# A gated expert layer: the first batch's rows turned by DMA inside stage one, its logits one tile later, gates by DMA

### What does this kernel compute?

```
x = x + tanh(g_xattn) * moe1(layernorm(x))     # x: (4, 512, 512) fp32
x = x + tanh(g_ffn)   * moe2(layernorm(x))

moe1: 4 experts, each token's expert from its id; Wg = Wu = Wd = ctx[e] (512 x 512)
      z = h @ ctx[e].T;  y = (silu(z) * z) @ ctx[e]
moe2: per batch of 512 tokens, gate_logits = mean over tokens of h @ gate_W.T (6 experts),
      the 2 best experts with renormalised softmax weights, each
      gelu(h @ W1[e] + b1[e]) @ W2[e] + b2[e]   (W1: 512 x 352, W2: 352 x 512)
```

### Which lines change?

- The first batch's `h2` is no longer transposed on TensorE (16 transposes in tile 14). ScalarE parts its four blocks into words after tiles 13 and 14, SyncE turns them by DMA, GpSimd joins blocks 0, 1 and 2, ScalarE joins block 3. The high parts and the low parts then come from SBUF, and later.
- The logits of batch 0 are made in tile 17 instead of 16, and the experts are chosen at the end of tile 17's steps on VectorE.
- Low parts of `h2T` and of the first weights are made after the last tile's steps, in another order.
- The two gate values are spread to all partitions by DMA (issued behind two other loads) and not by a product with ones; tanh waits for that DMA.
- TensorE's second group of warm-up work is 22 products of ones (bf16) instead of 10 transposes of the identity.
- In batch 0 of stage two VectorE weighs the second expert's first chunk before it chooses the next experts.

```diff
-    WARM = (30, 10, 9, 5)
+    WARM = (30, 22, 9, 5)
...
+        words_0 = nc.alloc_sbuf_tensor_at("words_0", [P, TT, 2, D], U16, offset=weights + 4 * WN * 4)
+        words_T_0 = nc.alloc_sbuf_tensor_at("words_T_0", [P, TT, 2 * KD, P], U16, offset=weights + 2 * WN * 4)
+        joined_0 = at("joined_0", [P, KD * S], FP32, place[3])
...
 SyncE
-            turn_row_words(range(EARLY + TURNED, TILES))
+            def turn_early_words(ts):
+                for t in ts:
+                    sp.wait_ge(early_words_made, t + 1)
+                    sp.dma_start_transpose(words_T_0[:, t], words_0[:, t].rearrange("p g d -> p (g d)")).then_inc(early_turned[t], 16)
+
+            turn_row_words(range(EARLY + TURNED, PREP + 5))
+            turn_early_words([0, 1])
+            turn_row_words([PREP + 5])
+            turn_early_words([2, 3])
+            turn_row_words([PREP + 6])
...
 GpSimd
+            def join_early(t):
+                pool.wait_ge(early_turned[t], 16)
+                to = joined_0[:, :].bitcast(U16).rearrange("p (k s g) -> p g k s", k=KD, g=2)
+                for g in range(2):
+                    pool.tensor_copy(to[:, g, :, t * P:(t + 1) * P], words_T_0[:, t, g * KD:(g + 1) * KD]).then_inc(early_joined, 1)
...
+                if j == PREP + 1:
+                    join_early(2)
                 scatter(j, j % RING)
...
                     gather(j + RING - 1, (j - 1) % RING)
+                if j == PREP:
+                    join_early(0)
+                    join_early(1)
...
 VectorE
             def row_step(j, between=None, ahead_of_up=None):
...
+                if ahead_of_up:
+                    ahead_of_up()
                 up(j)
...
             for j in range(PREP, TILES):
-                row_step(j, {PREP + 4: lambda: sum_gates(0), PREP + 5: lambda: choose(0)}.get(j))
+                if j == PREP + 5:
+                    row_step(j, lambda: sum_gates(0), lambda: scale_logits(0))
+                    choose(0)
+                    ffn_h_low(0, None, [0])
+                else:
+                    row_step(j)
...
-                if j == TILES - 1:
-                    split_low(0, 0, 0)
-                if PREP + 3 <= j:
-                    ffn_h_low(0, o_ps, [j - PREP - 3])
-                if j == PREP + 4:
-                    scale_logits(0)
-                if j == TILES - 1:
-                    split_low(0, 0, 1)
+            split_low(0, 0, 0)
+            ffn_h_low(0, None, [1])
+            split_low(0, 0, 1)
             a_low(TILES - 1, hT_ps, hT_hi, hT_lo)
+            ffn_h_low(0, None, [2])
             residual(TILES - 2)
+            ffn_h_low(0, None, [3])
             residual(TILES - 1, aT_ps)
             split_low(0, 0, 2)
...
                 else:
+                    weigh(b, 1, 0)
                     choose(b + 1)
-                    weigh(b, 1, 0)
                     fold(b)
...
 ScalarE
-            sc.dma_start(gates_in[:, 0:1], g_xattn.rearrange("(o n) -> o n", o=1)).then_inc(gates_here, 16)
-            sc.dma_start(gates_in[:, 1:2], g_ffn.rearrange("(o n) -> o n", o=1)).then_inc(gates_here, 16)
             sc.dma_start(gw_rows[:, :], gate_w).then_inc(gw_here, 16)
             sc.dma_start(b1_rows[:, MA:MA + F2], b1).then_inc(gw_here, 16)
+            sc.dma_start(gates_in[:, 0:1], g_xattn.partition_broadcast(P)).then_inc(gates_here, 16)
+            sc.dma_start(gates_in[:, 1:2], g_ffn.partition_broadcast(P)).then_inc(gates_here, 16)
...
-            sc.wait_ge(tanh_in, 1)
-            sc.activation(tg[:, :], z_ps[:, 0:2], ACT.Tanh).then_inc(tg_done, 1)
+            sc.wait_ge(gates_here, 32)
+            sc.activation(tg[:, :], gates_in[:, :], ACT.Tanh).then_inc(tg_done, 1)
...
+            def part_early_words(ts):
+                for t in ts:
+                    sc.wait_ge(h2_ready, t + 1)
+                    sc.activation(words_0[:, t], h2[:, t * D:(t + 1) * D].bitcast(U16).rearrange("p (d g) -> p g d", g=2),
+                                  ACT.Copy).then_inc(early_words_made, 1)
+            def join_last_early():
+                sc.wait_ge(early_turned[TT - 1], 16)
+                to = joined_0[:, :].bitcast(U16).rearrange("p (k s g) -> p g k s", k=KD, g=2)
+                sc.activation(to[:, :, :, (TT - 1) * P:TT * P], words_T_0[:, TT - 1].rearrange("p (g k) s -> p g k s", g=2),
+                              ACT.Copy).then_inc(last_early_joined, 1)
+            def early_high(ks):
+                sc.wait_ge(early_joined, 2 * (TT - 1))
+                sc.wait_ge(last_early_joined, 1)
+                ffn_h_high(0, None, ks)
             for j in range(PREP, TILES):
+                tile_step(j, (lambda: early_high([0])) if j == PREP + 4 else None)
+                if j == PREP + 1:
+                    part_early_words([0, 1])
+                if j == PREP + 2:
+                    part_early_words([2, 3])
                 if j == PREP + 3:
-                    tile_step(j, lambda: ffn_h_high(0, o_ps, [2]))
-                    ffn_h_high(0, o_ps, [3])
-                else:
-                    tile_step(j)
-                if j == PREP + 2:
-                    ffn_h_high(0, o_ps, [0, 1])
+                    join_last_early()
+                if j == PREP + 4:
+                    early_high([1, 2, 3])
...
 TensorE
-            spread_gates()
-            warm_up(WARM[1])
+            for _ in range(WARM[1]):
+                pe.matmul(o_ps[3][:, 0:P], ones_h[:, :], ones_h[:, :], start=True, stop=True)
...
-                if j == PREP + 4:
+                if j == PREP + 5:
                     logits(0)
                 if j + 1 < TILES:
-                    if j == PREP + 2:
-                        transpose_first_h2()
                     second_product(j - 1, e_before)
```

More of the change, by code:

```diff
@@ L201, in by_dma, with joined_of @@
             return 1 < b < B
+        def joined_of(b):
+            return joined[b % 2] if b else joined_0
         def rest_of(tensor, start, stop):
@@ L299, in flamingo_kernel @@
         get_rows = sb("get_rows", [P, TILES], U32)
-        gates_in = sb("gates_in", [1, 2])
+        gates_in = sb("gates_in", [P, 2])
         tg = sb("tg", [P, 2])
@@ L340, in flamingo_kernel @@
         first_rows_done, first_routed = sem("first_rows_done"), sem("first_routed")
-        routed, tanh_in, tg_done = sem("routed"), sem("tanh_in"), sem("tg_done")
+        routed, tg_done = sem("routed"), sem("tg_done")
         gwT_done, gwT_copied = sem("gwT_done"), sem("gwT_copied")
@@ L370, in flamingo_kernel @@
         words_turned = [sem(f"words_turned{t}") for t in range(TT)]
+        early_words_made, early_joined = sem("early_words_made"), sem("early_joined")
+        early_turned = [sem(f"early_turned{t}") for t in range(TT)]
+        last_early_joined = sem("last_early_joined")
         tiles_landed, warmed = sem("tiles_landed"), sem("warmed")
@@ L853, in _, with row_step @@
             ctx_low(15)
-            def row_step(j, between=None):
+            def row_step(j, between=None, ahead_of_up=None):
                 add(j - 2, y_ps)
@@ L902, in ffn_normalise @@
             def ffn_normalise(b, ts=range(TT)):
-                at_least(dve, h2T_done, KD * min(b, 2))
+                if b > 0:
+                    dve.wait_ge(early_words_made, TT)
+                at_least(dve, h2T_done, KD if b > 1 else 0)
                 at_least(dve, words_made, TT * (b - 2))
@@ L913, in ffn_h_low @@
                     hi, lo = h2T_of(b, k)
-                    turned = joined[b % 2][:, k * S:(k + 1) * S] if by_dma(b) else banks[k % len(banks)][:, :]
+                    turned = banks[k % len(banks)][:, :] if b == 1 else joined_of(b)[:, k * S:(k + 1) * S]
                     dve.tensor_tensor(lo, turned, hi.bitcast(FP32), ALU.subtract).then_inc(h2T_lo_done, 1)
@@ L1169, in ffn_h_high @@
                 for k in ks:
-                    if by_dma(b):
-                        turned = joined[b % 2][:, k * S:(k + 1) * S]
+                    if b != 1:
+                        turned = joined_of(b)[:, k * S:(k + 1) * S]
                     else:
-                        sc.wait_ge(h2T_done, KD * b + k + 1)
+                        sc.wait_ge(h2T_done, k + 1)
                         turned = banks[k % len(banks)][:, :]
@@ L1305, in _ @@
             pe.matmul(hT_ps[:, 2 * E:3 * E], ones_h[:, :], rowcnt[:, :], start=True, stop=True).then_inc(counts_done, 1)
-            def spread_gates():
-                pe.wait_ge(gates_here, 32)
-                pe.matmul(z_ps[:, 0:2], ones[0:1, :], gates_in[0:1, :], start=True, stop=True).then_inc(tanh_in, 1)
             def turn_small_tables():
@@ L1477, in transpose_h2 @@
                         last = pe.transpose(t_ps[k % 2][:, t * P:(t + 1) * P],
[L1478 to L1486, removed]
                                             h2[:, t * D + k * P:t * D + (k + 1) * P], ident[:, :])
```

### What does the profiler show before the change?

One profiled execution on the slowest core, in us unless ns is written; L12 is line 12 of the kernel. 1 busy time (PEld: TensorE's weight loads), 2 busy tenths in 40 slices (PEclk: granted clock), 3 DMA queues, 4 the chain that ended last, 5 costly groups with the idle time before them and its releaser, 6 DMA issues.

```text
span 271.9 us, 4389 instructions
## 1 busy us (share of the span) xinstructions
PE 265.9 (98%) x1320; PEld 219.0 (81%) x1320; DVE 211.4 (78%) x452; ACT 145.0 (53%) x210; POOL 117.7 (43%) x176
## 2 busy tenths in 40 slices
PE   8999999999999999999999999999999999999995
PEld 8888888887888888888888876788788877888783
DVE  8598978988888899687788676999498784868064
ACT  4662522286666777685358043789175953444120
POOL 6367058536666656344724013831267211910010
PEclk9999999999999999999999999999999999999999
DMA  6772024256654986531881543995399704940004
GB/s 197 274 213 95 2 77 156 77 123 169 140 116 117 270 190 93 146 77 42 267 257 77 166 147 86 336 244 174 101 295 218 216 0 118 322 163 0 0 0 154
DMA packets 45282, 40.24 MB, mean 148 GB/s; under 512 B 25256, under 2 KB 33710, under 8 KB 45260
## 3 DMA queue, kind: packets, MB, share of 16 engines
q1 hardware_dynamic: 42048, 29.83, 40.8%
q0 software_dynamic: 3040, 9.98, 12.6%
q10 hardware_dynamic: 172, 0.15, 0.2%
HBM read 25.52 MB, written 9.19 MB: 128 GB/s over the span
## 4 chain that ended last, share of the span: by engine, by line
PE 91%; DVE 4%; ACT 2%; POOL 1%; issue 0%; DVEq 0%; ACTq 0%
PE bank L1357 39%; PE bank L1331 12%; PE bank L1333 12%; PE bank L1332 12%; PE bank L1348 3%; PE bank L1409 2%; PE bank L1544 1%; PE bank L1545 1%; PE bank L1299 1%; PE bank L1339 1%; PE bank L1512 1%; DVE x_even L998 1%; PE bank L1295 1%; POOL expo L593 1%; PE bank L1511 1%; DVE ctx_lo L809 1%
## 5 line engine op out<-in xcount | busy, mean ns | idle before, releaser
L1331 PE MATMUL bank<-w_lo,ctx_hi 128*128 128x512 f32 x80 | 31.3, 392 | 0.0
L1333 PE MATMUL bank<-w_hi,ctx_lo 128*128 128x512 f32 x80 | 31.2, 390 | 0.0
L1332 PE MATMUL bank<-w_hi,ctx_hi 128*128 128x512 f32 x80 | 31.1, 389 | 0.0
L1212 ACT ACTIVATE act<-bank,tables 128x512 f32<-128x512 f32 x16 | 11.0, 687 | 32.9 <-PE bank L1333 32.1
L1088 ACT ACTIVATE aT_hi<-bank 128x512 fp32r<-128x512 f32 x18 | 10.8, 598 | 25.3 <-PE bank L1348 25.3
L537 POOL DMA_INDIRECT x_ring<-in_x,get_rows x17 | 17.0, 999 | 15.4 <-DVE put_rows L751 11.2
L1331 PE MATMUL bank<-ctx_lo,w_hi 128*128 128x512 f32 x60 | 23.6, 393 | 0.0
L549 POOL DMA_INDIRECT x_scratch<-x_ring,put_rows x17 | 21.4, 1262 | 4.8 <-POOL x_ring L548 4.6
L1357 PE MATMUL bank<-ctx_hi,hT_hi 128*128 (+1 forms) x80 | 23.4, 414 | 0.1
L1332 PE MATMUL bank<-ctx_hi,w_hi 128*128 128x512 f32 x60 | 23.4, 390 | 0.0
L1333 PE MATMUL bank<-ctx_hi,w_lo 128*128 128x512 f32 x60 | 23.4, 389 | 0.0
(11 more groups left out here) (236 smaller groups left out, 687.6 us busy)
## 6 DMA issues: line engine op xcount, KB each, us to landing
raw_ctx<-in_ctx SPq DMA_DIRECT2D x4, 1024.0 KB, 7.7
w_raw<-in_L_ffn_W SPq DMA_DIRECT2D x8, 512.0 KB, 4.8
x_even<-x_scratch SPq DMA_DIRECT2D x8, 257.0 KB, 4.4
w_raw<-in_L_ffn_W SPq DMA_DIRECT2D x8, 256.0 KB, 3.8
w_raw<-in_L_ffn_W SPq DMA_DIRECT2D x4, 448.0 KB, 3.7
out<-x_even SPq DMA_DIRECT2D x7, 256.0 KB, 2.4
w_raw<-in_L_ffn_W SPq DMA_DIRECT2D x4, 384.0 KB, 5.7
x_odd<-x_scratch SPq DMA_DIRECT2D x4, 257.0 KB, 3.5
```

The lines of the kernel that those rows point to most:

```text
L1212: sc.activation(act[:, c % 2, :], hid_ps[k % 2][:, :], ACT.Gelu, bias=b1_of(s, c, slice(0, P), chosen[s])).then_inc(gelu_done, 1)
L1331: pe.matmul(dst, s_hi, m_lo, start=first, stop=False)
L1332: pe.matmul(dst, s_hi, m_hi, start=False, stop=False)
L1333: return pe.matmul(dst, s_lo, m_hi, start=False, stop=last)
```

### What were the times without the change?

| | before |
|---|---|
| median of three runs | 273.93 us |
| the profiled execution's own time | 273.8 us |
| its span in the profile | 271.9 us |
| PE (TensorE) busy | 265.9 us (98%) |
| DVE (VectorE) busy | 211.4 us (78%) |
| ACT (ScalarE) busy | 145.0 us (53%) |
| POOL (GpSimd) busy | 117.7 us (43%) |
| share of PE in the chain that ended last | 91% |

### What was expected?

It took TensorE, busy 98% of the span, to bound the kernel. Terms -1.75 - 0.8 - 0.9 + 1.4 + 0.6 = -1.45 turned 273.9 into 272.4 us, between 270.2 and 274.7; faster 0.55, within half a per cent 0.28, slower 0.17.

### Faster or slower?

The kernel now needs 2.3% more time.

The changed kernel takes 280.3 us (median of four runs, 278.99 to 280.86) against 273.76 us (median of four), a ratio of 1.023 with a 95% interval of 1.017 to 1.029. The profiled execution took 280.52 us with a span of 278.6 us, 6.7 us more than before, and TensorE is busy 95% of it where it was 98%: it has 1.6 us less to do (264.3 against 265.9 us) and waits some 8 us more.

The account below looks back on a forecast made before the run.

Parts of the forecast that it names:

- the strongest way to slower: Turned blocks and weights late, GpSimd holding the inverse root, ScalarE the last activations, 2 us each beyond, start gives nothing: 275.5 us.
- the start: Before the first tile: shorter warm-up and earlier full pace gain, tanh waiting for DMA costs; taken as -0.8 us.
- the danger: At the start: tanh waits for 256 small elements of DMA, ahead of ScalarE's first context copy; no separate size.
- a possible gain of 1.85 us: At the start: about 0.35 us from shorter warm-up work, up to 1.5 us more from an earlier full pace.
- The pace of TensorE: First twelve context transposes: if products raise the pace earlier than transposes did, up to 1.5 us more comes back.
- The 0.35 us: At the start: 22 short products instead of ten transposes, and no gates product, end sooner by about 0.35 us.
- The late index: End of stage one: indices about 3.6 us later, last tile's activations behind the weights' copy; slack covers half, +1.4 us.
- The transposes and the weighing: Stage one: 16 transposes of the first batch go, -1.75 us; batch 0: weighing before choosing removes a TensorE wait, -0.9 us.
- The copies: Six GpSimd copies ahead of the last tile's inverse root, and four more word copies on ScalarE: +0.6 us.

### Why was the prediction wrong?

It forecast 272.4 us, between 270.2 and 274.7; the kernel takes 280.3 us. The sum itself adds up, but the case it called the strongest way to slower does not: GpSimd and ScalarE holding TensorE up for 2 us more each, with no gain at the start, make 277.2 us and not 275.5, and the range ended below either.

**The main cause, and the step that failed: the start.** The prediction gave the start a gain of 0.8 us. It named the danger, that tanh would wait for 256 small elements ahead of ScalarE's first context copy, and put no price of its own on it; it only took 0.8 of a possible gain of 1.85 us. The start costs 3.0 of the 6.6 us by which the last evictions come later, the largest single step: the first tile's product begins at 23.05 us where it began at 20.02. Tanh runs at 9.18 us instead of 5.14, the load of the next function's table (1.28 us) follows it, and ScalarE's first context copy comes at 10.93 us instead of 8.39. Before:

```profile
5.14 0.17 ACT L1111 ACTIVATE tg<-bank 128x2 f32<-128x2 f32 x1 [1.59 <-PE bank L1309]
...
8.39 0.60 ACT L1103 ACTIVATE ctx_hi<-bank 128x512 fp32r<-128x512 f32 x1 [1.56 <-PE bank L1409]
```

The changed kernel:

```profile
9.18 0.20 ACT L1148 ACTIVATE tg<-gates_in 128x2 f32<-128x2 f32 x1 [5.33 <-DMA gates_in<-in_g_ffn]
...
10.93 1.57 ACT L1140 ACTIVATE ctx_hi<-bank 128x512 fp32r<-128x512 f32 x3
```

With the gates loaded to one partition and spread by a product again, all else as changed, the first tile starts at 18.68 us, the last evictions come 5.97 us sooner than in the changed kernel, and the ratio to the kernel before is 1.002 instead of 1.023. The changed start alone, in the kernel before, makes a ratio of 1.011. Issuing the two broadcasts ahead of the two other loads leaves the first tile at 22.83 us (ratio 1.014): then the first context comes late, at 9.0 us instead of 6.6.

What passes meanwhile is seen in the DMA queues from 5 to 7.5 us (packets, MB, share of 16 engines). Queue 1 carries the contexts and queue 10 ScalarE's loads. Before:

```profile
q1 hardware_dynamic: 460, 0.91, 97.9%
q10 hardware_dynamic: 12, 0.01, 1.1%
```

The changed kernel:

```profile
q1 hardware_dynamic: 248, 0.48, 49.3%
q10 hardware_dynamic: 143, 0.00, 2.7%
```

And the changed kernel from 7.5 to 10 us:

```profile
q1 hardware_dynamic: 491, 0.99, 101.8%
q10 hardware_dynamic: 145, 0.00, 3.2%
```

From 5 to 7.5 us the contexts' traffic is halved while 143 small packets pass that take only 2.7% of the engines' time. But from 7.5 to 10 us as many small packets pass beside the contexts' full rate, and the first context had landed by 6.6 us, so the halving is not what the first tile waited for. That was the gates' own landing, at 9.2 us: by 5 us, 2.9 us after the second gate load's issue, queue 10 had moved only 24 packets, those of its other two loads included. The two gate loads have 256 elements where before there were two. The Trainium skill, "DMA: Bandwidth & Descriptors", Rules for kernel authors, advises to coalesce many small transfers into one; by that rule, the trace agrees. That the same two values, landed before 4.6 us as two elements, land at 9.2 us as 256 elements of 1 KB in all is shown by these runs. Whether it is the number of packets, the spread over 128 partitions or the one address that all of them read is not, nor what slows the contexts from 5 to 7.5 us.

**The pace of TensorE was right for the warm-up and missed for the wait.** The prediction's guess, that products of ones bring the full pace earlier than transposes do, held: with them alone the twelve context transposes took 1.53 us instead of 2.77 and the first tile started 1.35 us earlier. (The pace is read from these times; the granted clock of the profile stands at 1.00 from 7 to 9 us in both.) The 0.35 us that a shorter warm-up was to give did not come: the transposes began at 7.26 us instead of 7.23, and where the warm-up was over sooner they waited for the first context. But the late copies left TensorE idle for 3.43 us, and the granted clock fell behind that. In stretches of the changed kernel (busy times of PE, PEld, DVE, ACT, POOL; then the granted clock, DMA share, GB/s):

```profile
11.00:13.00 2.00, 1.42 (x12) 1.12 (x13) 0.00 (x0) 1.51 (x4) 0.00 (x0) 0.70 0.80 299
13.00:15.00 2.00, 2.00 (x24) 2.00 (x21) 1.16 (x5) 1.18 (x2) 0.65 (x1) 0.50 0.05 16
```

0.50 is the lower of the two levels, 1.2 GHz; before, both stretches stood at 1.00, 2.4 GHz. Four context transposes took 0.95 us there, where the kernel with the gates spread by a product needed 0.66, and from them to the next unbroken run of twelve it is 4.60 us (11.58 to 16.18) against 3.14 (8.67 to 11.81). So of the 4.37 us between the first tiles of these two kernels 2.91 are the late copy (10.93 against 8.02) and 1.46 come behind it, in the stretch of the lower clock. The Trainium skill, "TensorE: Matmul & The Clock Gate", What's actually happening, says that the clock has these two states and follows the engine's recent activity; the rows agree. The Trainium skill, "TensorE: Matmul & The Clock Gate", Part 4: PE-mode transpose, says that the full level doesn't engage for transposes, which don't count as busy in the same way. With ten transposes after the first thirty products the pace was still low, with 22 products it was full, which agrees; later stretches of transposes alone kept the full pace (sixteen in 1.97 us), which does not, and there the measurement decides.

**The late index was right in kind and too small.** The prediction took 1.4 us for weights that come a tile later. TensorE's last tile of stage one starts 2.50 us later against the transposes before it. The way is the one it described: ScalarE waits for the weights' DMA, and the last tile's turned activations stand behind that copy in its order. With the logits a tile later and nothing else changed, that step alone cost 2.1 us in the trace and the ratio was 1.005 (1.000 to 1.010).

**The transposes and the weighing were right.** The prediction took 1.75 us for 16 transposes taken off TensorE, and 0.9 us for weighing the second expert's chunk before choosing. The tile that lost the transposes shrank by 1.75 us. TensorE's wait of 0.9 us before the second expert's outputs went, and between batch 1's transposes and the last evictions the changed kernel is 0.85 us shorter; with that reorder alone the last evictions began 1.1 us earlier, though its time is not resolved (ratio 0.998, 0.993 to 1.002).

**The copies were too small a term.** 0.6 us was taken for GpSimd's and ScalarE's early copies; the two tiles behind them grew by 1.06 us together. By the trace it was not GpSimd: its last inverse root (118.94 us) ran 0.3 us behind its input. It was ScalarE, whose two copies of words (114.48 to 116.47 us) held the turned activations up; VectorE waited 1.64 us for them, and TensorE in its turn for VectorE's product (0.58 us at 120.86). No run took these copies out alone, so this cause is read from the trace and not tested.

**A term that was missing:** 2.65 us between the last tile and batch 1's transposes, 0.4 of it in the products between, which took 18.63 us instead of 18.20, and most of the rest a wait of 2.06 us for batch 1's rows. The last scatter was issued 6.1 us later than before (151.33 against 145.21), and from the issue of the rows' load to the start of their last normalising it was 6.4 us where it had been 4.9. It was 6.4 us with the changed start alone too, but 4.9 us with the gates spread by a product and 5.0 with the broadcasts issued first, so it isn't simply the broadcasts. What slowed it stays open, and with it some 1.5 us of the loss.

The sum, against 1.45 us of gain: start +3.03, transposes -1.77, copies +1.07, late index +2.50, batch 1's rows and the products before them +2.65, weighing -0.85, together the +6.63 us by which the last evictions came later.

### What carries over to other kernels?

Price a load by its elements and by what waits for it, not by its bytes alone: here 256 elements of 4 bytes among megabyte loads landed 7 us after their issue, and with them issued first the first large load came 2.4 us later. A product on an engine that is only warming up cost nothing here, as TensorE waited for the first context anyway, so taking it away gained nothing. And from what work moved off the busiest engine saves, take what comes later by the move: here 16 transposes saved 1.75 us, and the later choice of weights cost 2.50.

### What was not expected of the hardware?

- Two DMAs of 128 elements of 4 bytes each, among the contexts' load, took 7.07 us from issue to landing for the later one. From 5 to 7.5 us the contexts' queue moved 248 packets where it had moved 460 before, and from 7.5 to 10 us 491 beside as many small packets.
- After 3.43 us without work TensorE's granted clock stood at 0.50 from 13 to 15 us. In the kernel with the broadcasts first the clock fell within a wait of 2.98 us that ended at 9.03 us: it is 0.68 from 7 to 9 us and 0.50 from 9 to 13. Later in that kernel a wait of 2.2 us was followed by 0.57 from 144 to 146 us and 0.58 to 148; with the gates spread by a product a wait of 2.2 us left it at 1.00.
- The same start code (gates by a product, ten transposes) reached the first tile at 20.02, 19.42 and 20.10 us in three kernels: in the second one the twelve context transposes took 2.41 us, in the first 2.77. The moment at which TensorE's pace rises moves by some tenths of a microsecond from execution to execution.
